# A graph layer of two attention matrices: the diagonal tiles with one pass less by transposition, and own memory for the next batch's input tiles

## The chip, the cores and the metric

The kernel runs on one core of a Trainium2 chip. The metric is the device time of one execution in microseconds (us), lower is better. Before the change it was 1257.91 us, the median of three runs (1257.22 to 1258.41).

## The reference, cut to what matters

For each of 8 batches, N = 1024 rows and D = 512 features:

```
h   = relu(layernorm(x))
z_l = h @ W_lang.T ;  z_g = h @ W_grav.T ;  v = h @ W_V.T
A_l = max(zn @ zn.T, 0) * not_eye                   zn = z_l / |z_l|
A_g = exp(-max(sq + sq.T - 2 z_g @ z_g.T, 0) / (2 sigma^2)) * not_eye
K_m = (A_m * adj) / row sums                        for m in (l, g)
out = x + ((w K_l + (1 - w) K_g) @ v) @ W_O.T
```

Both products z @ z.T are symmetric, and `sq` and `|z_l|^2` are their diagonals. The results are f32.

## The kernel before, in words

Each f32 operand is held as two f16 planes, a high one (HI) and a low one (LO), and a product of two of them is three passes of f16 matmuls: `PASSES` = high x high, high x low, low x high. N is cut into T = 8 tiles of 128 rows, D into KC = 4 chunks of 128. W_V and W_O are multiplied into one matrix at the start (pieces "vo"), so that only three weight products stay: z for both matrices and v.

A batch is a list of pieces that `order(last)` writes out, and every engine walks the same list with semaphore waits between them:

- **diag**, 4 pieces: the 8 + 8 diagonal tiles (128 x 128) of both products, four tiles a piece; each tile takes 4 chunks x 3 passes = 12 matmuls of 128 columns. ScalarE copies them into `tri` (L656), VectorE sums each tile's diagonal into `sq` (L895), GpSimd takes the square roots (L573, `nrm`), VectorE makes the factors `col`, TensorE transposes them into a row (`colT`), and the row goes to DRAM and back into `rows`, spread over all partitions (`write_row`, `load_rows`).
- **v**, 8 pieces of 12 matmuls of 512 columns. ScalarE writes the high plane, VectorE the low one.
- **off**, the blocks right of the diagonal (20 pieces of 12 matmuls of 128 to 512 columns), which VectorE finishes with `col` and `rows` (L916, `finish`).
- **h**, 8 tiles of the next batch, with no TensorE work: statistics (VectorE), the factors of the normalisation (GpSimd), the relu (ScalarE L601), high and low plane into `hn` (L610, L763), and a DMA transposition into `hT`.
- the **aggregates**: 8 rows of K times v (L1149), between them the 16 **z** pieces of the next batch.

TensorE writes diag, v, off and z pieces into a ring of four PSUM banks (0 to 3). A piece waits until the piece four places ahead of it has been taken out. Banks 4 to 7 hold the aggregates, and `colT`.

Before the first batch stands a head, written out in the list `head` with the bank of each piece: transposed weights, the product vo, and h and z of batch 0. `first_pe` is TensorE's order of it.

`hn` lies in the memory of `kn`, and the tiles of x, `xl`, in that of `KT`; the aggregates use both. So the load of the next x waits for the first diag piece, and row 0's `kn` is written only when all 8 transpositions of h have landed (`high_row`).

## Time and profile before

| what | value |
|---|---|
| median of three runs | 1257.91 us |
| profiled execution's own time / its span | 1256.9 us / 1255.0 us |
| TensorE (PE) busy | 1240.1 us, 99% of the span, granted clock 1.00 |
| VectorE (DVE) / ScalarE (ACT) / GpSimd (POOL) busy | 66% / 42% / 22% |
| chain that ended last | PE 88%, DVE 5%, DMA 2%, ACT 2% |

A matmul's row in the profile gives its latency; since matmuls are pipelined, what one costs is the distance from its start to the start of the next. An engine's idle time matters only where TensorE then waits for it.

### The profile page before, as it was taken

The page shows a single profiled execution, that of the slowest core. Times are in us where ns is not written, and L with a number is a line of the kernel's source. Part 1 is how long each engine was busy: PE and PEld are TensorE (multiplying, and loading weights), DVE is VectorE, ACT ScalarE, POOL GpSimd, SP SyncE. Part 2 cuts the span into 40 slices and gives each one's busy share as a digit, 9 for nine tenths or more (in the row PEclk, how much of TensorE's full clock was granted, in tenths as well). Part 3 has the DMA queues.
Part 4 walks back from the last instruction along what each step waited for, and adds up shares of the span by engine and source line. Part 5 has one row for each costly group of instructions (what it writes and reads, how often), then busy time and mean ns, then how long its engine had stood idle before and what let it go on. Part 6 is the DMA issues. An engine that isn't in the chain of part 4 may idle for free.

```text
span 1255.0 us, 19606 instructions
## 1 busy us (share of the span) xinstructions
PE 1240.1 (99%) x7475; PEld 656.1 (52%) x7475; DVE 824.3 (66%) x2009; ACT 528.2 (42%) x769; POOL 276.4 (22%) x585
## 2 busy tenths in 40 slices
PE   7999999999999999999999999999999999999998
PEld 4465544655446554555446454465544655446653
DVE  5456776477754777457864678647876377763785
ACT  4334445244534345343462534524355244531331
POOL 3013231132402223032230313113222132400000
PEclk9999999999999999999999999999999999999999
DMA  6016478364874559653695637845478364971157
GB/s 252 1 34 139 89 182 184 108 151 97 196 177 119 121 111 206 153 145 76 139 205 164 120 82 164 192 133 139 89 171 198 99 144 101 201 180 61 51 114 189
DMA packets 337022, 171.76 MB, mean 137 GB/s; under 512 B 300960, under 2 KB 301088, under 8 KB 335904
## 3 DMA queue, kind: packets, MB, share of 16 engines
q1 hardware_dynamic: 336928, 170.51, 57.8%
q8 instruction: 59, 0.97, 0.3%
q14 instruction: 35, 0.29, 0.1%
HBM read 79.69 MB, written 16.84 MB: 77 GB/s over the span
## 4 chain that ended last, share of the span: by engine, by line
PE 88%; DVE 5%; issue 2%; DMA 2%; ACT 2%; SPq 0%; POOLq 0%; POOL 0%; ACTq 0%; DVEq 0%
PE bank L1011 66%; PE bank L1149 21%; DMA tri<-in_L_gnn_W_lang_dram 1%; DMA planeT<-plane 1%; ACT mask_g L720 1%; DVE mask_g L866 1%; ACT mask_l L720 0%; ACT mask_l L725 0%; PE bank L998 0%; DVE zT L757 0%; DVE mask_l L866 0%; DVE mask_g L855 0%; DMA adjm<-in_adj_dram 0%; DVE mask_l L855 0%; DVE xr L984 0%
## 5 line engine op out<-in xcount | busy, mean ns | idle before, releaser
L1011 PE MATMUL bank<-zT 128*128 128x128 f16 (+3 forms) x3456 | 380.2, 272 | 0.0
L1011 PE MATMUL bank<-hT,W 128*128 128x512 f16 x1536 | 341.6, 379 | 0.0
L1011 PEld LDWEIGHTS bank<-zT 128*128 128x128 f16 x3456 | 258.8, 98 | 123.6 <-DVE tri L916 0.3
L1149 PE MATMUL bank<-v,KT 128*128 128x512 f16 x1152 | 256.2, 379 | 0.3 <-DMA KT<-rows 0.3
L1011 PEld LDWEIGHTS bank<-hT,W 128*128 128x128 f16 x1536 | 150.1, 98 | 178.8 <-issue 0.6
L567 POOL COPY plane<-tri 128x256 uint16<-128x256 uint16 (+3 forms) x182 | 143.3, 823 | 258.6 <-DMA planeT<-plane 216.0
L1149 PEld LDWEIGHTS bank<-v,KT 128*128 128x128 f16 x1152 | 112.6, 98 | 135.8 <-issue 1.1
L725 ACT ACTIVATE mask_l<-mask_l,wr 128x1024 f32<-128x1024 f32 x64 | 73.4, 1147 | 231.3 <-DVE wr L875 231.3
L1011 PE MATMUL bank<-W,hT 128*128 128x512 f16 x768 | 168.4, 379 | 0.0
L757 DVE TENSOR_TENSOR zT<-bank,zT 128x512 f16<-128x512 f32 x128 | 87.3, 686 | 95.1 <-ACT zT L596 95.1
L880 DVE SCALAR_TENSOR_TENSOR mask_l<-mask_g,wr,mask_l 128x1024 f32<-128x1024 f32 x64 | 86.8, 1357 | 52.1 <-ACT mask_l L725 51.4
L1011 PEld LDWEIGHTS bank<-W,hT 128*128 128x128 f16 x768 | 74.8, 98 | 87.3
L916 DVE SCALAR_TENSOR_TENSOR tri<-bank,col,rows 128x512 f32<-128x512 f32 (+3 forms) x160 | 91.7, 586 | 40.1 <-PE bank L1011 39.6
L596 ACT ACTIVATE zT<-bank 128x512 f16<-128x512 f32 x128 | 70.1, 580 | 86.9 <-PE bank L1011 86.9
L552 POOL TENSOR_SCALAR_AFFINE_SELECT adjm<-adjm 128x128 f32<-128x128 f32 x64 | 27.5, 431 | 346.1 <-DMA adjm<-in_adj_dram 346.1
L734 ACT ACTIVATE tri<-tri,beta 128x1024 f32<-128x1024 f32 (+3 forms) x64 | 49.5, 774 | 115.9 <-DVE tri L916 115.8
L1149 PE MATMUL bank<-v,rows 128*128 128x512 f16 x384 | 85.5, 379 | 1.1 <-DVE xr L984 1.1
L984 DVE SCALAR_TENSOR_TENSOR xr<-bank,vun,xr 128x512 f32<-128x512 f32 x64 | 47.7, 745 | 56.4 <-PE bank L1149 43.6
L720 ACT ACTIVATE mask_l<-planeT 128x256 uint16<-128x256 uint16 (+6 forms) x49 | 65.9, 1346 | 26.2 <-DMA planeT<-plane 26.2
L757 DVE TENSOR_TENSOR v<-bank,v 128x512 f16<-128x512 f32 x64 | 43.9, 686 | 47.3 <-ACT v L596 47.3
L601 ACT ACTIVATE KT<-KT,ln 128x512 f32<-128x512 f32 x56 | 45.4, 812 | 63.3 <-POOL ln L539 62.6
L656 ACT ACTIVATE tri<-bank 128x128 f32<-128x128 f32 x128 | 25.1, 283 | 96.5 <-PE bank L1011 96.5
(96 smaller groups left out, 999.6 us busy)
## 6 DMA issues: line engine op xcount, KB each, us to landing
adjm<-in_adj_dram SPq DMA_DIRECT2D x64, 512.0 KB, 3.8
xr<-in_x_dram SPq DMA_DIRECT2D x64, 256.0 KB, 3.0
out_dram<-xr SPq DMA_DIRECT2D x64, 256.0 KB, 2.3
KT<-in_x_dram SPq DMA_DIRECT2D x56, 256.0 KB, 4.1
rows<-row_dram SPq DMA_DIRECT2D x8, 1024.0 KB, 5.5
v<-in_x_dram SPq DMA_DIRECT2D x4, 512.0 KB, 9.5
tri<-in_L_gnn_W_O_dram SPq DMA_DIRECT2D x4, 256.0 KB, 3.4
tri<-in_L_gnn_W_V_dram SPq DMA_DIRECT2D x4, 256.0 KB, 4.9
```

What stands on the lines that cost most here:

```text
L567: ins = nc.gpsimd.tensor_copy(planes_of(plane, m, i)[:, :, j:j + n, :], words)
L596: nc.scalar.activation(split_target(kind, k, HI), split_source(kind, where), ACT.Copy).then_inc(hi_ready[kind], 1)
L601: nc.scalar.activation(t, t, ACT.Relu, bias=ln[:, i, 3:4], scale=ln[:, i, 1:2]).then_inc(h_ready, 1)
L720: nc.scalar.activation(halves(masked(m, i)[:, 0:i * P].bitcast(U16).rearrange("p (j f) -> p j f", j=i)), planes_of(planeT, m, i), ACT.Copy ...
L725: nc.scalar.activation(masked(L, i), masked(L, i), ACT.Copy, scale=wr[:, i % 2, L:L + 1]).then_inc(lscaled, 1)
L734: nc.scalar.activation(t, t, ACT.Exp, scale=beta[:, 0:1]).then_inc(exp_ready, 1)
L757: nc.vector.tensor_tensor(split_target(kind, k, LO), split_source(kind, where), split_target(kind, k, HI), ALU.subtract).then_inc(lo_ready ...
L880: nc.vector.scalar_tensor_tensor(masked(L, i), masked(G, i), wr[:, i % 2, G:G + 1], masked(L, i), ALU.mult, ALU.add).then_inc(k_ready, 1)
L916: return nc.vector.scalar_tensor_tensor(tri_at(m, i, j, n), src, col[:, m, i:i + 1], rows[:, m, j * P:(j + n) * P], op, op)
L984: nc.vector.scalar_tensor_tensor(xr[:, i % 2, :], product_bank(i, last)[:, :], vun[:, 0:1], xr[:, i % 2, :], ALU.mult, ALU.add).then_inc(o ...
L1011: last = nc.tensor.matmul(dst, lhs(pl), rhs(pr), start=at == 0, stop=at == n - 1)
L1149: last = nc.tensor.matmul(product_bank(i, last_batch)[:, :], KT_of[i % KN][:, pl, j, :], v[:, pr, j, :], start=at == 0, stop=at == T * len ...
```

## The change

1. **Diagonal tiles.** The pass low x high of a diagonal tile is the transpose of its pass high x low. So TensorE does high x high into the ring bank (`EQUAL`) and high x low into a bank of 4 to 7 (`CROSS`, `cross_bank`); ScalarE copies both out (the second into `mask_l`), TensorE transposes the second (`turn`, one piece later), GpSimd adds the untransposed one to the tile and VectorE the transposed one (`add_turned`), and only then come the diagonal sums (`squares`). The last turn stands ahead of v piece 1. `colT` moves from v piece 3 to 5 (last batch: 2 to 3).
2. **Own memory.** `hn` and `xl` get memory of their own, and two waits go (`full["diag"]` on SyncE, `hT_landed` in `high_row`). The h tiles move: `H_AT` puts tile 0 behind v piece 3, ..., tile 4 behind v 7, and tiles 5, 6, 7 behind off pieces 0, 2, 3. `ROW_WRITE` is 2, and `load_rows` follows `write_row` at once. The z pieces go by halves of N, so that the first eight need only h tiles 0 to 3.
3. **Head.** h tiles 2 and 3 stand within the last vo piece (between its second and third matmul), h 4 to 7 and the weights of `w1` in other places, in other banks.

TensorE's rows for the diag pieces of the second batch, before (bank0 to bank3 are the ring, zT0 and zT1 the two matrices, W2 the v weights):

```order
L1011 MATMUL bank0<-zT0 128x128 x48
L1011 MATMUL bank1<-zT0 128x128 x48
L1011 MATMUL bank2<-zT1 128x128 x48
L1011 MATMUL bank3<-zT1 128x128 x48
L1011 MATMUL bank0<-W2,hT 128x512 x12
```

and now (L1040 with `ident` is a transposition):

```order
L1053 MATMUL bank0<-zT0 128x128 x16
L1053 MATMUL bank7<-zT0 128x128 x16
L1053 MATMUL bank1<-zT0 128x128 x16
L1053 MATMUL bank6<-zT0 128x128 x16
L1040 MATMUL bank7<-ident,mask_l 128x128 x4
L1053 MATMUL bank2<-zT1 128x128 x16
L1053 MATMUL bank5<-zT1 128x128 x16
L1040 MATMUL bank6<-ident,mask_l 128x128 x4
L1053 MATMUL bank3<-zT1 128x128 x16
L1053 MATMUL bank4<-zT1 128x128 x16
L1040 MATMUL bank5<-ident,mask_l 128x128 x4
L1053 MATMUL bank0<-W2,hT 128x512 x12
```

A piece is 32 matmuls of 128 columns where it was 48, and four transpositions of f32 tiles follow, one piece late.

ScalarE's rows where v ends and off begins, before (L596 takes v pieces 6 and 7, L610 and L601 are the high plane and the relu of h tiles, L734 the exponential of row 0):

```order
L596 ACTIVATE v<-bank 128x512 [waits v_full]
L610 ACTIVATE kn<-KT 128x512 [waits h_ready,hT_landed0]
L601 ACTIVATE KT<-KT,ln 128x512 [waits ln_ready]
L596 ACTIVATE v<-bank 128x512 [waits v_full]
L610 ACTIVATE kn<-KT 128x512 [waits h_ready,hT_landed1]
L601 ACTIVATE KT<-KT,ln 128x512 [waits ln_ready]
L610 ACTIVATE kn<-KT 128x512 [waits h_ready,hT_landed0]
L601 ACTIVATE KT<-KT,ln 128x512 [waits ln_ready]
L610 ACTIVATE kn<-KT 128x512 [waits h_ready,hT_landed1]
L734 ACTIVATE tri<-tri,beta 128x1024 [waits off_done]
```

and now (L623 takes v piece 7, L637 and L628 are of h tiles 4 to 7, L760 is the exponential):

```order
L623 ACTIVATE v<-bank 128x512 [waits v_full]
L637 ACTIVATE hn<-xl 128x512 [waits h_ready,hT_landed0]
L628 ACTIVATE xl<-xl,ln 128x512 [waits ln_ready]
L637 ACTIVATE hn<-xl 128x512 [waits h_ready,hT_landed1]
L628 ACTIVATE xl<-xl,ln 128x512 [waits ln_ready]
L637 ACTIVATE hn<-xl 128x512 [waits h_ready,hT_landed0]
L628 ACTIVATE xl<-xl,ln 128x512 [waits ln_ready]
L760 ACTIVATE tri<-tri,beta 128x1024 [waits off_done]
L637 ACTIVATE hn<-xl 128x512 [waits h_ready,hT_landed1]
```

Tile 4 stood behind v piece 6 and now stands behind v piece 7, and tile 7 now stands behind the exponential of row 0.

The diff, cut to its core:

```diff
...
 PASSES = ((HI, HI), (HI, LO), (LO, HI))
+EQUAL, CROSS = ((HI, HI),), ((HI, LO),)
...
     V_LATE = 4
-    H_BEHIND = 2
-    COLT_AT = {False: 3, True: 2}
+    H_AT = {("v", 3): 0, ("v", 4): 1, ("v", 5): 2, ("v", 6): 3, ("v", 7): 4, ("off", 0): 5, ("off", 2): 6, ("off", 3): 7}
+    COLT_AT = {False: 5, True: 3}
...
                 seq.append(("v", k))
-                if k >= H_BEHIND:
-                    seq.append(("h", k - H_BEHIND))
+                if ("v", k) in H_AT:
+                    seq.append(("h", H_AT["v", k]))
             seq.append(("off", k))
-            if not last and k < H_BEHIND:
-                seq.append(("h", T - H_BEHIND + k))
+            if not last and ("off", k) in H_AT:
+                seq.append(("h", H_AT["off", k]))
...
         return [2 * s + 1] if s < T - 1 else [ZT - 1] if s == T else []
-    ROW_WRITE = 1
+    ROW_WRITE = 2
...
         colT_bank = kv_bank
+        cross_bank = bank[:PM - 1:-1]
...
         XL = 4
-        hn = kn[:, :, :].rearrange("p a n -> p (a n)").rearrange("p (i f) -> p i f", i=2)
-        xl = KT[:, :, :, :, :].rearrange("p a q j n -> p (a q j n)").bitcast(F32).rearrange("p (t d) -> p t d", t=XL)
+        hn = sb("hn", [P, 2, 2 * D], F16)
+        xl = sb("xl", [P, XL, D])
...
             return [((kind, k), n) for k, n in zip(ks, banks)]
-        head = pieces("wo", range(KC), (4, 5, 6, 7)) + pieces("vo", (0, 1), (4, 5)) + pieces("mx", (0,), (6,)) + \
-            pieces("w0", range(KC), (0, 1, 2, 3)) + pieces("h", (0, 1), (4, 5)) + pieces("vo", (2,), (6,)) + \
-            pieces("h", (2, 3), (4, 5)) + pieces("vo", (3,), (7,)) + \
-            [piece for k in range(KC - 1) for piece in pieces("z", (k,), (k,)) + pieces("h", (4 + k,), (4 + k,))] + \
-            pieces("z", (KC - 1,), (KC - 1,)) + pieces("mx", (1,), (7,)) + pieces("h", (T - 1,), (7,)) + pieces("w1", range(KC), (4, 5, 6, 7)) + \
-            pieces("z", range(KC, 3 * KC), (0, 1, 2, 3) * 2) + pieces("mx", (2,), (4,)) + pieces("z", range(3 * KC, ZT), (0, 1, 2, 3))
+        head = pieces("wo", range(KC), (4, 5, 6, 7)) + pieces("vo", (0, 1), (4, 5)) + pieces("mx", (0,), (7,)) + \
+            pieces("w0", range(KC), (0, 1, 2, 3)) + pieces("h", (0, 1), (4, 5)) + pieces("vo", (2,), (6,)) + pieces("h", (2, 3), (4, 5)) + pieces("vo", (3,), (7,)) + \
+            pieces("z", (0, 1), (0, 1)) + pieces("mx", (1,), (6,)) + pieces("w1", (0, 1), (7, 4)) + pieces("z", (2,), (2,)) + \
+            pieces("w1", (2, 3), (5, 6)) + pieces("z", (3,), (3,)) + pieces("h", (4, 5), (7, 4)) + pieces("z", (4,), (0,)) + \
+            pieces("h", (6,), (5,)) + pieces("z", (5,), (1,)) + pieces("h", (7,), (6,)) + pieces("z", range(6, 3 * KC), (2, 3, 0, 1, 2, 3)) + \
+            pieces("mx", (2,), (4,)) + pieces("z", range(3 * KC, ZT), (0, 1, 2, 3))
         first_pe = first[:at] + first[at + 1:at + 1 + KC] + first[at:at + 1] + first[at + 1 + KC:]
+        within_vo = [("h", 2), ("h", 3)]
+        first_pe = [piece for piece in first_pe if piece not in within_vo]
...
             return tri[:, m, at:at + n * P]
+        def diag_tiles(k):
+            m, i0 = k * HB // T, k * HB % T
+            return [i0 + (i if i0 < T // 2 else HB - 1 - i) for i in range(HB)]
+        def diag_at(k):
+            m, tiles = k * HB // T, diag_tiles(k)
+            first, step = tile_at(tiles[0], tiles[0]), tile_at(tiles[1], tiles[1]) - tile_at(tiles[0], tiles[0])
+            return tri[:, m, :].rearrange("p (t f) -> p t f", t=TILES)[:, first:first + (HB - 1) * step + 1:step, :]
+        def cross_at(k):
+            return mask_l[:, 1 + k // HALF, k % HALF * BANK:(k % HALF + 1) * BANK]
+        def four(ap):
+            return ap.rearrange("p (i f) -> p i f", i=HB)
         def z_tile(k):
-            return k // (KC * HALF), k % KC, k // KC % HALF
+            return k // KC % 2, k % KC, k // (2 * KC)
...
                 if not last:
-                    sp.wait_ge(full["diag"], nth(DG, b, 0))
                             write_row(b)
+                            load_rows(b)
                         transpose_h(b, i)
-                        if i == ROW_WRITE:
-                            load_rows(b)
...
             def batch(b, last):
-                pool.wait_ge(sq_ready, nth(1, b, 0))
+                for k in range(DG):
+                    pool.wait_ge(cross_copied, nth(DG, b, k))
+                    pool.wait_ge(diag_copied, nth(DG, b, k))
+                    nc.gpsimd.tensor_tensor(diag_at(k), diag_at(k), four(cross_at(k)), ALU.add).then_inc(diag_added, 1)
+                pool.wait_ge(sq_ready, nth(2, b, 0))
...
                     act.wait_ge(full["diag"], nth(DG, b, k))
-                    m, i0 = k * HB // T, k * HB % T
-                    for i in range(HB):
-                        ins = nc.scalar.activation(tri_at(m, i0 + i, i0 + i, 1), where["diag", k][0][:, i * P:(i + 1) * P], ACT.Copy)
-                    ins.then_inc(diag_copied, 1)
+                    nc.scalar.activation(diag_at(k), four(where["diag", k][0][:, :]), ACT.Copy).then_inc(diag_copied, 1)
+                    act.wait_ge(cross_full, nth(DG, b, k))
+                    nc.scalar.activation(cross_at(k), cross_bank[k][:, :], ACT.Copy).then_inc(cross_copied, 1)
...
                 act.wait_ge(k_ready, nth(T, b, i))
-                if i == 0 and not last:
-                    for k in range(2):
-                        act.wait_ge(hT_landed[k], landed(b, T - 1))
...
                 steps[1] = 0
-                for m in (L, G):
-                    for i in range(T):
-                        if i % HB == 0:
-                            dve.wait_ge(diag_copied, nth(DG, b, (m * T + i) // HB))
+                def add_turned(k):
+                    dve.wait_ge(diag_added, nth(DG, b, k))
+                    dve.wait_ge(turned, nth(DG, b, k))
+                    nc.vector.tensor_tensor(diag_at(k), four(cross_bank[k][:, :]), diag_at(k), ALU.add).then_inc(diag_whole, 1)
+                def squares(k):
+                    m = k * HB // T
+                    dve.wait_ge(diag_whole, nth(DG, b, k))
+                    for i in diag_tiles(k):
                                                              accum_out=sq[:, m, i:i + 1])
-                    if m == L:
+                    if k % 2 == 1:
                         ins.then_inc(sq_ready, 1)
+                add_turned(0)
+                for k in range(1, DG - 1):
+                    add_turned(k)
+                    squares(k - 1)
                 low("v", b, 0, where["v", 0][0])
+                add_turned(DG - 1)
+                squares(DG - 2)
                 nc.vector.tensor_scalar(col[:, L, :], nrm[:, :], wun[:, L:L + 1], None, ALU.mult)
+                low("v", b, 1, where["v", 1][0])
+                squares(DG - 1)
+                dve.wait_ge(sq_ready, nth(2, b, 1))
                 nc.vector.tensor_scalar_mul(col[:, G, :], sq[:, G, :], 0.5).then_inc(col_ready, 1)
-                low("v", b, 1, where["v", 1][0])
...
                 return last
-            pe.wait_ge(ident_ready, 1)
-            for kind, k in first_pe:
+            def head_bank(kind, k):
                 where, before = FIRST[kind, k]
                 if before:
                     freed, base = HEAD_FREED[before[0]]
                     pe.wait_ge(freed, base + before[1] + 1)
+                return where
+            pe.wait_ge(ident_ready, 1)
+            for kind, k in first_pe:
+                where = head_bank(kind, k)
...
                                                 start=f == 0, stop=f == KC - 1)
+                        if k == KC - 1 and f == 1:
+                            for _, t in within_vo:
+                                h_piece(0, t, head_bank("h", t), x0[:, t, :])
...
                 if kind == "z":
+                    if k in (0, 2 * KC):
+                        pe.wait_ge(lo_ready["h"], T // 2 if k == 0 else T)
                     if k in (0, KC):
-                        pe.wait_ge(lo_ready["h"], T // 2 if k == 0 else T)
-                    if k in (0, 2 * KC):
...
                             last.then_inc(raw_full, 1)
+                def turn(k):
+                    pe.wait_ge(cross_copied, nth(DG, b, k))
+                    for i in range(HB):
+                        last = transpose(cross_bank[k][:, i * P:(i + 1) * P], cross_at(k)[:, i * P:(i + 1) * P])
+                    last.then_inc(turned, 1)
...
                         m, i0 = k * HB // T, k * HB % T
-                        if i0 == 0:
-                            pe.wait_ge(lo_ready["z"], nth(ZT, b, (m + 1) * ZT // 2 - 1))
-                        for i in range(HB):
-                            last = gram(m, i0 + i, i0 + i, 1, bank_[:, i * P:(i + 1) * P])
+                        pe.wait_ge(lo_ready["z"], nth(ZT, b, i0 // HB * 2 * KC + m * KC + KC - 1))
+                        tiles = diag_tiles(k)
+                        for i, t in enumerate(tiles):
+                            last = gram(m, t, t, 1, bank_[:, i * P:(i + 1) * P], EQUAL)
                         last.then_inc(full["diag"], 1)
+                        if b > 0:
+                            pe.wait_ge(out_ready, nth(T, b - 1, T // 2 + k))
+                        else:
+                            pe.wait_ge(wall_ready, 3)
+                        for i, t in enumerate(tiles):
+                            last = gram(m, t, t, 1, cross_bank[k][:, i * P:(i + 1) * P], CROSS)
+                        last.then_inc(cross_full, 1)
+                        if k > 0:
+                            turn(k - 1)
+                    if (kind, k) == ("v", 1):
+                        turn(DG - 1)
...
                     if not last_batch:
-                        if k == 0:
+                        if k in (0, 2 * KC):
                             for j in range(2):
-                                pe.wait_ge(hT_landed[j], landed(b, T - 1))
+                                pe.wait_ge(hT_landed[j], landed(b, T // 2 - 1 if k == 0 else T - 1))
...
```

## Rows read from the trace of the kernel before

**Rows 1.** The page: busy time of TensorE, and its granted clock in 40 slices.
```profile
PE 1240.1 (99%) x7475; PEld 656.1 (52%) x7475; DVE 824.3 (66%) x2009; ACT 528.2 (42%) x769; POOL 276.4 (22%) x585
...
PEclk9999999999999999999999999999999999999999
```

**Rows 2.** TensorE in order of time, second batch: start us, duration us, what.
```profile
226.99 10.88 PE L1011 MATMUL bank<-zT 128*128 128x128 f16 x192
237.71 7.93 PE L1011 MATMUL bank<-W,hT 128*128 128x512 f16 x36
245.48 0.27 PE L998 MATMUL bank<-ident,col 128*16 128x128 f32 x1
...
258.54 36.60 PE L1011 MATMUL bank<-zT 128*128 128x512 f16 x240
...
377.86 2.34 PE L1011 MATMUL bank<-zT 128*128 128x128 f16 x39
```

**Rows 3.** TensorE in order of time, head of the kernel; brackets: idle before, releaser.
```profile
14.79 1.91 PE L998 MATMUL bank<-ident,tri 128*128 128x128 f32 x16
16.54 0.27 PE L998 MATMUL bank<-ident,wide 128*128 128x128 f32 x1
...
18.07 3.70 PE L1060 MATMUL bank<-mask_l,tri 128*128 128x512 f32 x8 [0.39 <-DVE wall L801]
22.95 0.66 PE L998 MATMUL bank<-ident,v 128*128 128x128 f32 x4 [1.19 <-DVE hT L757]
24.35 0.66 PE L998 MATMUL bank<-ident,v 128*128 128x128 f32 x4 [0.74 <-DVE hT L757]
...
28.28 2.75 PE L1011 MATMUL bank<-hT,W 128*128 128x512 f16 x12
...
41.73 0.66 PE L998 MATMUL bank<-ident,v 128*128 128x128 f32 x4 [1.50 <-DVE wall L801]
```

**Rows 4.** VectorE in the head: the low plane of h tile 3.
```profile
26.65 0.69 DVE L757 TENSOR_TENSOR hT<-bank,hT 128x512 f16<-128x512 f32 x1
```

**Rows 5.** Stages: length, busy of PE, PEld, DVE, ACT, POOL, clock, DMA share, GB/s.
```profile
1200.80:1224.30 23.50, 21.45 (x123) 12.53 (x122) 21.62 (x57) 8.57 (x9) 0.88 (x3) 1.00 0.60 134
```

**Rows 6.** All engines in order of time, from 60 us: ScalarE behind the last z.
```profile
76.17 2.55 ACT L647 ACTIVATE W<-mask_g,wsc 128x512 f16<-128x512 f32 x4
```

**Rows 7.** Groups by line, shapes apart: busy us, mean ns, idle before.
```profile
L624 ACT ACTIVATE mask_g<-bank 128x512 f32<-128x512 f32 x4 | 2.4, 599 | 3.3 <-PE bank L1060 3.3
...
L567 POOL COPY plane<-tri 128x1024 uint16<-128x1024 uint16 x56 | 69.0, 1239 | 191.5 <-DMA planeT<-plane 191.5
L552 POOL TENSOR_SCALAR_AFFINE_SELECT adjm<-adjm 128x128 f32<-128x128 f32 x64 | 27.5, 431 | 346.1 <-DMA adjm<-in_adj_dram 346.1
L573 POOL TENSOR_TENSOR nrm<-sq,half_pos 128x8 f32<-128x8 f32 x8 | 13.3, 1658 | 192.8 <-DVE mask_l L895 192.8
```

**Rows 8.** All engines in order of time, second batch, v into off.
```profile
242.08 0.81 ACT L601 ACTIVATE KT<-KT,ln 128x512 f32<-128x512 f32 x1 [3.39 <-POOL ln L539]
...
249.65 0.37 SPq L429 DMA_DIRECT2D row_dram<-colT  x1
...
253.22 0.35 SPq L434 DMA_DIRECT2D rows<-row_dram  x1
...
254.16 1.35 SPq L387 DMA_TRANSPOSE hT<-kn  x1
...
260.68 0.63 ACT L610 ACTIVATE kn<-KT 128x512 f16<-128x512 f32 x1 [3.00 <-DMA hT<-kn]
...
266.13 0.74 DVE L916 SCALAR_TENSOR_TENSOR tri<-bank,col,rows 128x512 f32<-128x512 f32 x1
```

More of the change, by code:

```diff
@@ L237, in gnn_kernel @@
         lo_ready = {k: sem(f"{k}_lo") for k in ("v", "h", "z")}
+        cross_full, cross_copied, turned = sem("cross_full"), sem("cross_copied"), sem("turned")
+        diag_added, diag_whole = sem("diag_added"), sem("diag_whole")
         diag_copied, off_done = sem("diag_copied"), sem("off_done")
@@ L639, in _ @@
                     make_h(0, k + 2, x0[:, k + 2, :])
-                if (kind, k) == ("z", KC):
+                if (kind, k) == ("z", 2 * KC):
                     act.wait_ge(gs_loaded, 32)
@@ L1003, in free_of, with product @@
                 pe.wait_ge(FREED[kind], nth(COUNT[kind], batch_of(kind, b) + back, k))
[L1005 to L1007 removed]
+            def product(dst, pairs, passes=PASSES):
+                n = len(pairs) * len(passes)
                 at = 0
                 for lhs, rhs in pairs:
[L1010 removed]
+                    for pl, pr in passes:
                         last = nc.tensor.matmul(dst, lhs(pl), rhs(pr), start=at == 0, stop=at == n - 1)
@@ L1030, in v_piece, with gram @@
                 last.then_inc(full["v"], 1)
-            def gram(m, i, j, n, dst):
+            def gram(m, i, j, n, dst, passes=PASSES):
                 return product(dst, [(lambda p, c=c: zT[m][:, p, c, i * P:(i + 1) * P],
-                                      lambda p, c=c: zT[m][:, p, c, j * P:(j + n) * P]) for c in range(KC)])
+                                      lambda p, c=c: zT[m][:, p, c, j * P:(j + n) * P]) for c in range(KC)], passes)
             def transpose_weights(w, k, where):
```

11 lines of the change are left out of this document (5 added, 6 removed).

## The prediction

> **What bounds the kernel now.** I read the page first: TensorE is busy 1240.1 of 1255.0 us, with its clock at full grant in every slice [rows 1], and the chain that ended last is 88% TensorE. Then TensorE in order of time: the reader should see that a steady batch has no hole. The second batch runs from 226.99 to 377.86 us, 150.87 us, and its diag stage is 237.71 - 226.99 = 10.72 us for 192 matmuls, so 55.8 ns each [rows 2]. The holes are in the head: waits of 0.39, 1.19, 0.74 and 1.50 us are of the kind that this change touches [rows 3]. So this is a kernel in which a matmul less is time less, for as long as the ring of four banks never has to wait for another engine. The working goes by the profiled execution (1256.9 us; the median of the runs is 1.0 us above it).
>
> **Diagonal tiles, TensorE's side.** Per batch 16 tiles x 4 chunks x 1 pass = 64 matmuls of 128 columns go: 64 x 55.8 ns = 3.57 us. Added are 16 transpositions of f32 tiles. A row gives each some 270 ns, but that is latency: 16 stand from 14.79 to 16.54 us, 1.75 us, 109 ns from start to start, and the f16 matmuls behind them are not held up [rows 3]. So 3.57 - 1.75 = 1.82 us a batch, and x 8 = **14.6 us less**. The granted clock stays at 1.00 in a stretch of the last batch with over 40 such transpositions, also with short waits [rows 5].
>
> A page speaks against it: the Trainium skill ("TensorE: Matmul & The Clock Gate", Part 4: PE-mode transpose) gives about 275 ns for a transposition within a kernel and says that transpositions don't count as activity for the clock. At 275 ns the 128 of them would cost 35 us and the change would lose. The trace disagrees with both halves, by 109 ns and the clock of 1.00.
>
> **Diagonal tiles, the other engines.** I count from the start of a diag stage. TensorE is through diag at 8.5 us (10.7 before), reaches v4 at 19.3, colT at 21.9, off0 at 29.8 and off4 at 38.8 (off0 to off3 are 24 matmuls of 512 and 24 of 384 columns, 9.1 us).
> - ScalarE: two copies of 128x512 a piece at 0.60 us [rows 7], 1.2 us in the 2.2 us that TensorE needs for a piece. A turn waits for a copy that ended about a microsecond earlier. Nothing on the path, except in batch 0: there ScalarE still writes the high v weights for 2.55 us from 76.17, and first waits for it to end 3.25 us after the last z [rows 6]. The first turn is due at 3.57 and gets its copy at about 4.6: **+1.0 us**, once.
> - GpSimd: four adds of 128x512 f32. No row shows one. Nearest below: the copy of as many bytes, 1.24 us; above: the affine select at 431 ns for 128 columns, 1.72 us for 512 [rows 7]. I take 1.3, by the copy. The last add starts at 8.9 and ends at 10.2; then `nrm` takes 1.66 [rows 7], to about 12.1. The Trainium skill ("GPSIMD Engine Reference", 3.1 Elementwise) has 2.6 cycles per element for a two-input add, from which I estimate 1.2 us; the sum would be the same.
> - The first relu of the next batch (it waited 3.39 us for GpSimd before [rows 8]) is ready at 13.7, and high v0 stands behind it, so v0's low plane ends at 15.8; v4 wants the bank at 19.3. Cover 3.5 us.
> - VectorE has four adds more (0.7 us each), split around low v0 and low v1. Behind low v0: add 0.7, squares 0.9, three small ones 0.7, low v1 0.7, squares 0.9, so `col` is ready at 19.9, for colT at 21.9. Cover 2.0 us. In the last batch there are no statistics in between and `col` comes at 16.8, but TensorE is at v3 at 16.7: **+0.2 us**.
>
> **Own memory and h tiles.** Both dropped waits were not on TensorE's path (it has no hole), so they give nothing themselves; what counts is whether the later h tiles delay off. VectorE does h4 before it finishes off0, and TensorE's off4 waits for off0's bank. Before: rows were requested at 253.22, the transposition behind that request at 254.16 let ScalarE go on only at 260.68, 6.5 us later, and off0 was finished at 266.8 [rows 8], 39.8 us after the start of the batch, against off4's need at 40.6: cover 0.8 us. Now: h0 stands one v piece later, but v itself is 2.2 us earlier. colT leaves ScalarE at 25.9 (behind the relus of h1 and h2), the row is written at 26.3, rows are requested about 2.6 to 3.6 us later (3.57 before, 249.65 to 253.22), say 28.9, the third transposition goes at 29.6 and lands after 6.5, at 36.1. Then high 0.6, low 0.7, statistics 0.9, the diagonal tile 0.3, off0 0.7: 39.3, against 38.8. That is a wait of some 0.4 us. Behind the waiting off4 stand only off5 and later pieces; off8 needs off4's finish, and between them VectorE now also waits for h7, whose ScalarE part stands behind the 1.15 us exponential of row 0; by the same walk off4 is done at 47.2 and off8 is due at 47.2, level. Bounds: 0 (each step may be 0.5 us shorter, and the ring absorbs it) and 1.4 a batch (row write at its longest, 3.6 us, on top). I take the walk, 0.4 x 7 batches = **+2.8 us**. The z pieces by halves only loosen a wait.
>
> **Head.** mx0 in another bank frees vo2 from its 0.39 us wait. With half of vo3 (1.8 us) ahead of h2, h2 is due at 23.1 and finds its bank (free at 22.95): the 1.19 us go. h3 still starts at 24.35, as its bank comes free only then; the second half of vo3 ends at 26.6. z0 needs the low plane of h3, which ends at 27.3 [rows 4], as ScalarE's and VectorE's chains of h tiles are bound by themselves, so z0 starts at about 27.4 instead of 28.28: 0.9 us. The wait of 1.50 for mx1's result goes, since a z piece stands behind each pair of w1: **-2.4 us**. Bounds 0 and -3.8 (all four waits).
>
> **Sum.** 1256.9 - 14.6 + 1.0 + 0.2 + 2.8 - 2.4 = 1243.9 us of its own, with the 1.0 us to the median **1244.9 us**.
>
> **Rivals.**
> 1. *The ring waits more in off.* If the third transposition lands later than the 6.5 us, or its request slips, each microsecond is one on TensorE in 7 batches, since the cover is used up. For: the same stretch had only 0.8 us of cover, and VectorE has 2.8 us more work per batch. Against: x is now requested earlier, so less traffic meets the rows. At 1 to 2 us a batch instead of 0.4: 1249 to 1256.
> 2. *GpSimd's add is slow: slower than before.* Place: `diag_added`, for which VectorE waits. Above 2.1 us an add the four are serial, from 2.8 us on; at 2.8 us each they end at 14.0, `col` at 23.8 and colT waits 1.9 us; that is the point from which the gain of 15.8 us is gone. At 3.2 us each: `col` at 25.4, 3.5 us x 8 = 28 us, so 1269. For: `nrm` shows that GpSimd can need 1.66 us for 8 columns. Against: that is a power; copies and selects are at 1.2 to 1.7 [rows 7].
> 3. *A transposition costs its latency*, 0.27 us, since each group stands alone between f16 matmuls: 128 x 0.27 = 34.6 against 28.6 us saved, so 1265. This is the page's rule as a mechanism. Against: 109 ns [rows 3].
> 4. *The low x high pass hides nothing and gives nothing*: the waits take exactly what the pass gives, as the ring is bound by VectorE in v and off. Then about 1257. VectorE is at 66% with holes, so I doubt it.
> 5. *No wait arises in off and the head gives all*: 1256.9 - 14.6 + 1.2 - 3.8 + 1.0 = 1240.7.
>
> **Numbers.** My forecast (waits in off of 0 to 0.8 us a batch, 1241.5 to 1248) 70%; rival 1, 15%; rival 5 or better, 7%; rival 4, 3%; rivals 2 and 3, 5% together. The range reaches from rival 5 into rival 1: 1240.7 to 1252. A measurement tells 0.2% (2.5 us) from no change: faster 0.92, same 0.03, slower 0.05.
>
> **What would show it.** Between the first diag matmul and v0, 8.5 to 8.9 us instead of 10.7, of it 109 ns per transposition; GpSimd's add at 1.2 to 1.7 us; a hole of about 1 us ahead of the first turn of batch 0 and none ahead of others; z0 at about 27.4 and the first diag at about 73.1 us; a steady period of 149.0 us plus the wait ahead of off4. Wrong it would be if transpositions stood 270 ns apart, if colT waited for `col`, or if off4 to off8 waited over 1 us a batch.

## The result, and the profile after

The changed kernel takes 1242.80 us (median of 4 runs, 1241.47 to 1243.87), the kernel before in the same series 1258.16 us (4 runs, 1257.22 to 1259.60). The ratio is 0.9877, with a 95% interval of 0.9865 to 0.9888: 15.4 us faster. The forecast was 1244.9 us in a range of 1240.7 to 1252.

The profiled execution took 1241.47 us, its span is 1239.8 us. The page of the kernel after, to be held against [rows 1]:

```profile
PE 1227.7 (99%) x7091; PEld 642.5 (52%) x7091; DVE 846.7 (68%) x2041; ACT 541.6 (44%) x705; POOL 312.0 (25%) x617
...
PEclk9999999999999999999999999999999999999999
...
PE 94%; DMA 2%; DVE 1%; issue 1%; ACT 1%; SPq 0%; POOL 0%; POOLq 0%; DVEq 0%
```

TensorE is busy 12.4 us less, and the chain that ended last is TensorE's for 94% instead of 88%. The second batch in order of time on TensorE (start, duration, line, operation, count; in brackets the idle time before it and what ended it), to be held against [rows 2]:

```profile
223.76 3.74 PE L1053 MATMUL bank<-zT 128*128 128x128 f16 x64
227.34 0.61 PE L1040 MATMUL bank<-ident,mask_l 128*128 128x128 f32 x4
227.78 1.95 PE L1053 MATMUL bank<-zT 128*128 128x128 f16 x32
229.57 0.60 PE L1040 MATMUL bank<-ident,mask_l 128*128 128x128 f32 x4
230.01 1.95 PE L1053 MATMUL bank<-zT 128*128 128x128 f16 x32
231.79 0.61 PE L1040 MATMUL bank<-ident,mask_l 128*128 128x128 f32 x4
232.24 2.75 PE L1053 MATMUL bank<-W,hT 128*128 128x512 f16 x12
234.83 0.60 PE L1040 MATMUL bank<-ident,mask_l 128*128 128x128 f32 x4
235.26 10.52 PE L1053 MATMUL bank<-W,hT 128*128 128x512 f16 x48
```

The reader is to look at starts, not at durations. A group of four transpositions has a duration of 0.61 us, but the matmul behind it starts 227.78 - 227.34 = 0.44 us later: 110 ns each. From the first diag matmul to v0 it is 232.24 - 223.76 = 8.48 us (10.72 before). The batch starts 149.06 us ahead of the next (372.82), against 150.87: 1.81 us a batch.

Where the 15.2 us of the span (1255.0 to 1239.8) went, by the first diag matmul of each batch: the stretch ahead of the first w0 transposition +2.2; from there to the first diag matmul 60.68 to 56.95, -3.7; batch 0 151.52 to 149.79, -1.7; batches 1 to 6 905.21 to 894.87, -10.3; the last batch and the end -1.6.

All of TensorE's waits in the kernel after (total, times, longest, in us):

```profile
PE bank L1040 <- DMA tri<-in_L_gnn_W_O_dram: 3.7, 1, 3.7
PE bank L1040 <- DVE mask_l L887: 1.2, 1, 1.2
PE bank L1217 <- DVE xr L1026: 1.2, 1, 1.2
PE bank L1040 <- DVE v L783: 0.8, 1, 0.8
PE bank L1053 <- issue: 0.7, 1, 0.7
PE bank L1040 <- ACT mask_l L689: 0.5, 1, 0.5
PE bank L1053 <- DVE tri L958: 0.2, 1, 0.2
PE bank L1040 <- DVE hT L783: 0.2, 1, 0.2
```

The forecast had a wait for the finish of off0 (the row of `tri`) in each of seven batches, 2.8 us. Here it is 0.2 us. But it does not stay so from one execution to the next, as the first experiment shows.

### The profile page after: what moved, and what is told of

Same layout as the page of the kernel before. It is cut to its first block, busy times and chain, and to the rows that moved or that the text cites. A ratio compares the mean times of both kernels' runs of the same rounds, so it can differ in the third digit from the quotient of the medians.

```text
span 1239.8 us, 18925 instructions
## 1 busy us (share of the span) xinstructions
PE 1227.7 (99%) x7091; PEld 642.5 (52%) x7091; DVE 846.7 (68%) x2041; ACT 541.6 (44%) x705; POOL 312.0 (25%) x617
## 4 chain that ended last, share of the span: by engine, by line
PE 94%; DMA 2%; DVE 1%; issue 1%; ACT 1%; SPq 0%; POOL 0%; POOLq 0%; DVEq 0%
PE bank L1053 66%; PE bank L1217 26%; PE bank L1040 2%; PE bank L1107 1%; DMA hT<-hn 1%; DMA adjm<-in_adj_dram 0%; DMA tri<-in_L_gnn_W_O_dram 0%; DMA row_dram<-colT 0%; DVE xr L1026 0%; DVE W L814 0%; SPq L412 0%; ACT W L680 0%; DVE hn L789 0%; DVE v L783 0%; DVE hT L783 0%
## 5 line engine op out<-in xcount | busy, mean ns | idle before, releaser
L1053 PE MATMUL bank<-zT 128*128 128x128 f16 (+3 forms) x2944 | 354.3, 282 | 0.2 <-DVE tri L958 0.2
L1053 PEld LDWEIGHTS bank<-zT 128*128 128x128 f16 x2944 | 231.3, 98 | 124.3 <-DVE tri L958 1.3
L623 ACT ACTIVATE zT<-bank 128x512 f16<-128x512 f32 x128 | 70.3, 582 | 88.6 <-PE bank L1053 88.6
L760 ACT ACTIVATE tri<-tri,beta 128x1024 f32<-128x1024 f32 (+3 forms) x64 | 49.3, 771 | 89.2 <-DVE tri L958 89.1
L598 POOL TENSOR_TENSOR tri<-tri,mask_l 128x512 f32<-128x512 f32 x32 | 41.4, 1297 | 174.6 <-ACT mask_l L689 174.6
L628 ACT ACTIVATE xl<-xl,ln 128x512 f32<-128x512 f32 x56 | 45.4, 810 | 74.3 <-POOL ln L562 74.2
```

The source lines that it names most:

```text
L623: nc.scalar.activation(split_target(kind, k, HI), split_source(kind, where), ACT.Copy).then_inc(hi_ready[kind], 1)
L628: nc.scalar.activation(t, t, ACT.Relu, bias=ln[:, i, 3:4], scale=ln[:, i, 1:2]).then_inc(h_ready, 1)
L760: nc.scalar.activation(t, t, ACT.Exp, scale=beta[:, 0:1]).then_inc(exp_ready, 1)
L1053: last = nc.tensor.matmul(dst, lhs(pl), rhs(pr), start=at == 0, stop=at == n - 1)
```

## The experiments

My theory was the prediction's own: the time is TensorE's count of matmuls and transpositions at their start-to-start time, plus few waits; the places of h, `col` and colT are there to keep waits away. The rivals: own memory or the places give a part of the gain; the head gives more or less than its holes.

The results, each against runs of the kernel before on the same chip (ratio with its 95% interval):

| kernel | us | ratio to before |
|---|---|---|
| changed kernel again | 1242.57 | 0.9878 (0.9864 to 0.9893) |
| shared memory again | 1242.44 | 0.9875 (0.9861 to 0.9889) |
| h at its old places | 1253.70 | 0.9965 (0.9951 to 0.9979) |
| turn in f16 | 1235.23 | 0.9819 (0.9805 to 0.9832) |
| three passes again | 1256.39 | 0.9981 (0.9971 to 0.9990) |
| turns done twice | 1256.00 | 0.9977 (0.9968 to 0.9987) |
| turn at once | 1272.53 | 1.0111 (1.0093 to 1.0128) |
| old head | 1249.00 | 0.9922 (0.9901 to 0.9943) |
| old head and old z order | 1245.91 | 0.9901 (0.9884 to 0.9917) |
| diagonal change alone | 1280.78 | 1.0186 (1.0165 to 1.0206) |
| the same, colT later | 1272.74 | 1.0121 (1.0106 to 1.0136) |
| GpSimd's add twice | 1266.38 | 1.0074 (1.0053 to 1.0095) |

### The changed kernel again

No edit. 

> The changed kernel once more, on the same chip as the three below, as their measure. Its runs so far have a median of 1242.8 us (1241.5 to 1243.9). In the profile: steady period 149.06 us; first w0 transposition between 14.8 us (as in the kernel before) and 17.0 us (as in the changed kernel's first profile). If that start varies from execution to execution, it explains the spread of 2.4 us; if it is a property of the changed kernel, it is 17.0 again.

Measured: 1242.57 us, the profiled execution 1244.7. The first w0 transposition starts at 15.14 us and not at 17.02; in the profiles of the eleven other kernels below it starts anywhere from 15.07 to 17.28. So the +2.2 us of the budget above is no property of the change. But two batches of this execution are long, 151.51 and 150.74 us, and each holds one long wait (a third batch has one of 0.46 us):

```profile
711.92 27.53 PE L1053 MATMUL bank<-zT 128*128 128x512 f16 x192 [2.27 <-DVE tri L958]
...
862.66 27.53 PE L1053 MATMUL bank<-zT 128*128 128x512 f16 x192 [1.51 <-DVE tri L958]
```

That is off4 waiting for the finish of off0, the wait of the prediction. Followed back in the first of the two: ScalarE's high plane of h4 waits for the DMA transposition of an earlier h tile.

```profile
708.76 0.63 ACT L637 ACTIVATE hn<-xl 128x512 f16<-128x512 f32 x1 [6.92 <-DMA hT<-hn]
```

The third transposition of the batch was issued at 699.96, so it let ScalarE go on 8.8 us later. In the second batch of the first profile it was 5.9 us (253.13 to 259.05), and there is no wait. off4 is due at 670.66 + 38.8 = 709.5, and off0's finish begins at 711.12.

The second long batch has another cause. There the transposition lets ScalarE go on after 6.4 us (852.14 to 858.52), as in batches with little or no wait. But VectorE, between h4's low plane and off0's finish, waits for the load of the x tile of h5:

```profile
860.77 0.69 DVE L797 BATCH_NORM_STATS2 stats<-xl 128x6 f32<-128x512 f32 x1 [0.90 <-DMA xl<-in_x_dram]
```

And the rows were requested 3.47 us after the row's write (848.21 to 851.68), against 2.86 in the second batch of the first profile. So what makes off4 wait is DMA in both, but not always the transposition.

### Shared memory again, and the old places of h

```diff
-        hn = sb("hn", [P, 2, 2 * D], F16)
-        xl = sb("xl", [P, XL, D])
+        hn = kn[...]    # as before, with the wait of SyncE for the first diag piece
+        xl = KT[...]    # and that of ScalarE's first row copy for the last h transposition
```

> The changed kernel, but x and h of the next batch lie again in the memory of the row copies, with the two waits that go with it (x is requested when the first diag piece is full; ScalarE's first row copy waits for the last h transposition). Theory: both waits are off TensorE's path, so within 1 us of the changed kernel (1242.8). Rival: own memory is a part of the gain, since x then lands earlier and leaves the rows' transfer alone; with the landing of the third transposition back at 6.5 us instead of 5.9 and the request 0.5 us later, off4 waits 0.4 to 1.0 us x 7: 1245.6 to 1250.

Measured: 1242.44 us, no difference. Own memory gives nothing by itself, as the prediction said. The profile has the same kind of wait for `tri`, 2.0 us in all, 1.6 of it once, behind a third transposition that let ScalarE go on 8.1 us after its issue (699.68 to 707.80).

```diff
-    H_AT = {("v", 3): 0, ("v", 4): 1, ... ("off", 0): 5, ("off", 2): 6, ("off", 3): 7}
+    H_AT = {("v", 2): 0, ("v", 3): 1, ... ("v", 7): 5, ("off", 0): 6, ("off", 1): 7}
```

> The changed kernel with the next batch's h tiles behind v2 to v7, off0 and off1, as before, and not behind v3 to v7, off0, off2 and off3. Theory: the low v chain of VectorE and the late col are the reason for the later places: h0 behind v2 puts a low h plane (0.7 us) and statistics ahead of low v3, cover 3.5 us, so no wait in v; the row's write stands behind h transpositions 0 and 1 on SyncE and colT is later than h1, so h transpositions 2 and 3 come no earlier. Then within 1 us of 1242.8. Rival: h7 behind off1 instead of off3 puts it ahead of off4's finish, off0 is finished after off4 is due, 0.5 to 1 us x 7: 1246 to 1250.

Measured: 1253.70 us, 11.1 more, above both theories. TensorE in the second batch, then VectorE in the stretch that it waits for:

```profile
262.63 2.12 PE L1053 MATMUL bank<-zT 128*128 128x384 f16 x12 [0.47 <-DVE v L783]
265.32 4.07 PE L1053 MATMUL bank<-zT 128*128 128x512 f16 x24 [0.57 <-DVE tri L958]
```

```profile
260.48 0.69 DVE L789 TENSOR_TENSOR hn<-xl,hn 128x512 f16<-128x512 f32 x1 [4.41 <-ACT hn L637]
261.09 0.69 DVE L797 BATCH_NORM_STATS2 stats<-xl 128x6 f32<-128x512 f32 x1
...
261.91 0.66 DVE L783 TENSOR_TENSOR v<-bank,v 128x512 f16<-128x512 f32 x1
```

The same late transposition now holds h4 ahead of the planes of v7, not behind them: VectorE sits idle 4.41 us and then writes the low v7 at 261.91, whose bank an off piece wants. Two chains wait instead of one (9.8 us in the profile: `tri` 5.1, `v` 4.7). I had argued the places from the order of SyncE's queue alone. So the later places of h are what makes this change work; they save no work, they put the wait for the DMA where the ring of banks can take it.

### The turn: once, twice, at once, and in f16

Three passes again, the rest of the change kept:

```diff
-   last = gram(m, t, t, 1, bank_[...], EQUAL)     # then CROSS into its own bank, turn, adds
+   last = gram(m, t, t, 1, bank_[...], PASSES)
```

> The changed kernel with the diagonal tiles by three passes of matmuls again: no cross bank, no turns, no adds on GpSimd and VectorE. Head, own memory and places of h stay changed. Theory: this takes back 1.82 us x 8 = 14.6 us and the wait of 0.5 us ahead of the first turn, so 1242.8 + 14.1 = 1256.9 at most, 1.3 us below the kernel before; the head's 3.7 us would then be offset by the later start seen in one execution (2.2 us), so 1254.5 to 1257. Rival: the diag pass gives only a part, and own memory and places give the rest: then under 1252.

Measured: 1256.39 us. A batch without waits is 150.87 us again, to the hundredth; in the profiled execution two of the first seven are so, and in the other five off waits for `tri`, 3.6 us in all. The pass is 1.04% of the time (0.9981 - 0.9877), 13.1 us of the 15.4. What is left of the change without it, 0.9981 of the kernel before, is worth 2.4 us.

```diff
-   for i in range(HB):
+   for i in [i for _ in range(2) for i in range(HB)]:
        last = transpose(cross_bank[k][...], cross_at(k)[...])
```

> Every turn of a cross bank is done twice (the second writes the same again), 128 f32 transpositions more. Theory: 109 ns each, +14.0 us, 1256.8; VectorE gets each turned bank 0.44 us later, which its cover of 2.0 us ahead of col takes. Rival: a transposition costs more once it stands in longer rows, or the clock's grant falls in some slice: up to 270 ns each, +35 us, 1277.

Measured: 1256.00 us. A batch without waits is 150.81 us, 1.75 more for 16 transpositions: 109.4 ns each. The clock is granted in full in every slice.

```diff
-   if k > 0:
-       turn(k - 1)
+   turn(k)
```

> Turn k stands right behind cross product k, not behind cross product k + 1. Theory: TensorE then waits for ScalarE's copies each time: the diag copy (0.60) is done beside the cross product (0.9), then semaphore, the cross copy 0.60 and semaphore, about 0.8 to 1.0 us per turn, 32 turns: +26 to +32 us, 1269 to 1275. Rival: the wait is taken out of later ones (the ring would have waited for the same copies), so less than half of it, under 1257.

Measured: 1272.53 us, by the theory. TensorE in the second batch:

```profile
228.13 1.95 PE L1053 MATMUL bank<-zT 128*128 128x128 f16 x32
230.76 0.66 PE L1040 MATMUL bank<-ident,mask_l 128*128 128x128 f32 x4 [0.69 <-ACT mask_l L689]
231.26 1.95 PE L1053 MATMUL bank<-zT 128*128 128x128 f16 x32
```

From one piece to the next it is 3.13 us (231.26 - 228.13); with the turn one piece later it is 2.22 (230.01 - 227.78). So 0.91 us x 32 = 29 us, of which the trace calls 0.69 idle. The rest is overlap that is lost: 0.16 us at the end of the last matmul (a row of 1.95 us, behind which a busy TensorE starts the next after 1.79) and 0.06 us in the turn (0.50 instead of 0.44 to the next start).

Last, the turn as a plain f16 matmul. ScalarE writes low x high as f16, the identity is f16; low x high is itself the small term.

```diff
-   return mask_l[:, 1 + k // HALF, ...]
+   return mask_l[:, 1 + k // HALF, ...].bitcast(F16)[:, 0:BANK]
...
-   last = transpose(cross_bank[k][...], cross_at(k)[...])
+   last = nc.tensor.matmul(cross_bank[k][...], cross_at(k)[...], ident16[:, :], start=True, stop=True)
```

> ScalarE copies low x high as f16, and TensorE turns it by a plain f16 matmul with an f16 identity instead of an f32 transposition; the rest is the changed kernel. Theory: an f32 transposition stands 109 ns from the next, a 128-column f16 matmul 55.8 ns, so 128 x 53 ns = 6.8 us less than the changed kernel, 1236.0. Rival A: the start-to-start time is set by something that f16 shares (the load of the weights, the group of four), then 1242.8 as the changed kernel. Rival B: off0's finish at t = 38.4 does not move with TensorE, while off4 is due 0.9 us earlier, at 37.9: waits of 0.4 us x 7 come back, 1239.

Measured: 1235.23 us (1234.67 to 1236.54), 7.3 less than the changed kernel beside it; the theory had 6.8. TensorE in the second batch:

```profile
225.26 0.39 PE L1164 MATMUL bank<-ident,mask_l 128*128 128x128 f16 x4
225.48 1.95 PE L1056 MATMUL bank<-zT 128*128 128x128 f16 x32
```

Four turns in 0.22 us, 55 ns each; a batch without waits is 148.18 to 148.22 us, 0.87 less. The wait of rival B did not come in this execution (0.2 us in all).

### The head

```diff
-   head = ... pieces("z", (0, 1), (0, 1)) + pieces("mx", (1,), (6,)) + pieces("w1", (0, 1), (7, 4)) + ...
-   within_vo = [("h", 2), ("h", 3)]
+   head = ...      # the list of before
+   within_vo = []
```

> The changed kernel with the head of before (banks and order up to the first diag piece). Theory by the comparison of the two traces from the first w0 transposition to the first diag matmul (60.68 against 56.95 us): +3.7 us, 1246.5. Rival by the prediction: +2.4 us, 1245.2. Second rival: the later start of the first w0 transposition (17.02 against 14.79) belongs to the changed head, so only 1.5 us are gained net: 1244.3.

Measured: 1249.00 us, 6.4 more than the changed kernel and above all three theories. The edit was not a clean undo, and TensorE's rows in the head show why:

```profile
42.51 2.23 PE L1040 MATMUL bank<-ident,tri 128*128 128x128 f32 x16
46.80 22.57 PE L1053 MATMUL bank<-hT,W 128*128 128x512 f16 x96 [2.07 <-DVE W L814]
```

The z pieces of the changed kernel want w1 after four of them, and in the old list w1 comes just ahead: a new wait of 2.07 us. And the 96 matmuls take 22.57 us instead of 20.88 in the kernel before. The granted clock in stretches of 2 us tells why (busy time, clock):

```profile
44.00:46.00 2.00, 0.66 (x4) 1.00 0.00 0
46.00:48.00 2.00, 1.20 (x5) 0.89 0.01 4
48.00:50.00 2.00, 2.00 (x6) 0.50 0.00 0
50.00:52.00 2.00, 2.00 (x9) 0.75 0.00 0
```

After two holes, of 1.50 us ahead of 42.01 and of 2.07 us, TensorE runs at its lower level (1.2 GHz) for some 3 us: 1.7 us more. So I took back the order of the z pieces too (`z_tile` and the waits that go with it):

> The changed kernel with the head of before and, this time, the order of the z pieces of before too (all of the language ones first, by both halves of the tokens). Theory: the run with the old head alone had a new wait of 2.07 us for the low w1 and 1.7 us at the lower clock behind it (96 matmuls in 22.57 instead of 20.88 us), as the new z order wants w1 after four z pieces and not after eight; both go here. From the first w0 transposition to the first diag matmul 60.7 us as in the kernel before (63.7 with the old head alone, 57.0 in the changed kernel), total 1242.6 + 3.7 = 1246.3. Rival: the z order by halves is itself worth something in the steady batches (it wants h7 four z pieces later), then over 1248; second rival, by the prediction's 2.4 us for the head: 1245.0.

Measured: 1245.91 us, 3.3 more than the changed kernel by the medians and 2.9 by the ratios (0.9901 and 0.9878), whose intervals overlap. The traces settle it: here the first w0 transposition starts at 15.80 us and the first diag matmul at 75.79; with the changed head and w0 at 15.78 and 15.81 us (f16 turn, shared memory) it is at 72.73 and 72.75. Batches without waits are 149.06 us, so the order of z by itself gives nothing there. The head is worth 3.0 us.

The head's longest wait in the kernel before stood behind mx1. Its row, 1.78 us ahead of the h tile at 41.73 in [rows 3]:

```profile
39.95 0.27 PE L998 MATMUL bank<-ident,wide 128*128 128x128 f32 x1
```

### The diagonal change alone

The kernel before with nothing but the new diagonal pass (its copies, adds and squares with it), h and colT where they were:

```diff
     COLT_AT = {False: 3, True: 2}     # kept
...
+    EQUAL, CROSS, turn, add_turned, squares as in the changed kernel
```

> The kernel before with the low x high pass by transposition alone: no new head, no own memory, h tiles and colT where they were (colT ahead of v3, in the last batch ahead of v2). Theory: 14.6 us go, but col comes at t = 19.9 with colT due at 16.7 (in the last batch 16.8 against 14.3), so 3.2 us x 7 + 2.5 are given back, 25 us: 1258.2 - 14.6 + 25 = 1268, slower than the kernel before. Rival: the later waits absorb it (the ring in off waits less), then 1244 to 1250. The difference to the changed kernel tells what the places of colT and h are worth.

Measured: 1280.78 us: 22.7 us *slower* than the kernel before. TensorE in the second batch, and the granted clock behind the hole:

```profile
241.66 5.34 PE L1053 MATMUL bank<-W,hT 128*128 128x512 f16 x24
250.17 0.38 PE L1040 MATMUL bank<-ident,col 128*16 128x128 f32 x1 [3.17 <-DVE col L951]
250.34 8.01 PE L1053 MATMUL bank<-W,hT 128*128 128x512 f16 x30
```

```profile
249.00:250.00 1.00, 0.00 (x0) 0.85 0.00 0
250.00:251.00 1.00, 0.83 (x3) 0.50 0.00 0
251.00:252.00 1.00, 1.00 (x3) 0.50 0.00 0
252.00:253.00 1.00, 1.00 (x4) 0.50 0.41 85
253.00:254.00 1.00, 1.00 (x6) 0.94 0.95 178
```

The wait for `col` is the 3.2 us that I expected, 24.6 us in all. What I had not counted is the clock: granted at half behind the hole, it costs 1.5 us in this batch (30 matmuls of 512 columns in 8.01 us, at 216 ns they would be 6.5). It does so in six of the eight batches, 1.4 to 2.9 us each (the 60 matmuls behind colT take 14.46 to 15.98 us there), together 10.5 us. In the first batch the same hole of 3.17 us has no such effect: the clock stays at 1.00 and the 60 matmuls take 13.11 us. Behind the 2.46 us of the last batch it stays too. From start to start seven of the eight holes cost 3.33 us each and the last 2.6, 25.9 in all, and turn 0 of batch 0 0.7. So 25.9 + 10.5 + 0.7 - 14.6 = +22.5 us, and +22.7 was measured.

With colT ahead of v5, as in the changed kernel, but h and the row's write as before:

```diff
-    COLT_AT = {False: 3, True: 2}
+    COLT_AT = {False: 5, True: 3}
```

> As the kernel with the diagonal change alone, but colT ahead of v5 (last batch v3), as in the changed kernel; the row's write stays ahead of h transposition 1 on SyncE, the h tiles stay behind v2 to v7, off0, off1. Theory: no wait for col, but h transpositions 1 and later wait on SyncE for the row's write (colT copied at about t = 24), and with h7 behind off1 off0 is finished late, as in the run with the earlier h places (+11 us against the changed kernel): 1258.2 - 14.6 + 11 = 1254.6, or more. Rival: places of h cost nothing here since own memory is not taken either: 1246 to 1248.

Measured: 1272.74 us. No wait for `col`, but 19.2 us for low planes of v, in 12 waits. On SyncE's queue the row's write, which needs colT, stands ahead of h transposition 1:

```profile
252.00 1.23 SPq L410 DMA_TRANSPOSE hT<-kn  x1
...
257.39 0.34 SPq L452 DMA_DIRECT2D row_dram<-colT  x1
257.85 1.23 SPq L410 DMA_TRANSPOSE hT<-kn  x1
```

The second transposition goes 5.9 us after the first, ScalarE waits for it ahead of the planes of v, and TensorE's off piece waits 2.06 us at 267.27, again with the clock behind it at 0.59. The expectation, 1254.6 us with +11 us for early h, was too low by 18 us. So colT, the row's write and the places of h have to move together; I did not run them one by one in every combination.

### GpSimd's add twice

```diff
+   nc.gpsimd.tensor_tensor(four(spare_add[:, :]), diag_at(k), four(cross_at(k)), ALU.add)
    nc.gpsimd.tensor_tensor(diag_at(k), diag_at(k), four(cross_at(k)), ALU.add)
```

> Ahead of each of GpSimd's adds it adds the same operands once more into memory of its own, so a piece costs it 2.6 us and not 1.3. Theory: its four pieces are then serial, the last ends at about t = 13.3 and not 10.2; col comes 3.1 us later, at t = 23.0 against colT's 21.9: 1.1 us x 7; last batch 3.1 us; and off0's finish follows, up to 0.4 us x 7 more: +11 to +14, 1254 to 1257. Rival: GpSimd has cover enough, so under +3 us, 1245.5.

Measured: 1266.38 us, 23.8 more than the changed kernel and not 11 to 14. The four pieces are serial as expected (the last ends at 242.4, t = 12.7). TensorE's waits of the kinds in question, in the profiled execution:

```profile
PE bank L1057 <- DVE tri L962: 12.0, 7, 3.1
PE bank L1044 <- DVE col L955: 8.6, 8, 1.8
PE bank L1057 <- DVE v L787: 2.7, 6, 1.9
```

The waits for `col` are below the 10.8 us that I expected. What I priced wrongly is the wait ahead of off4 for off0's finish: 12.0 us and not up to 2.8. In the second batch ScalarE copies colT out at t = 28.3, in the changed kernel at t = 25.2 (257.95 - 229.68 and 248.96 - 223.76), so the row and the transposition behind it leave 3.1 us later, while TensorE itself was only 1.5 us later when it made colT (t = 23.3 against 21.9). The 2.7 us for low planes of v I had not expected at all.

The delay of `col` has two parts, as VectorE and GpSimd side by side show:

```profile
238.62 1.34 DVE L932 SCALAR_TENSOR_TENSOR mask_l<-tri,ident 128x128 f32<-128x128 f32 x1
...
239.89 1.34 DVE L932 SCALAR_TENSOR_TENSOR mask_l<-tri,ident 128x128 f32<-128x128 f32 x1
```

```profile
238.49 1.32 POOL L602 TENSOR_TENSOR tri<-tri,mask_l 128x512 f32<-128x512 f32 x1
239.77 1.31 POOL L601 TENSOR_TENSOR spare_add<-tri,mask_l 128x512 f32<-128x512 f32 x1
```

GpSimd's adds follow each other without a gap, and besides VectorE's squares wait for them. A square of 128 columns takes 0.28 us alone. Here each ends just after one of GpSimd's adds does (239.96 after 239.81, 241.23 after 241.08): one square per add. Rival 2 of the prediction had a right place and too low a price: it charged colT's wait alone, and not the row's way to off4.

## Why the prediction was right, and where its steps were off

- **Diagonal tiles, TensorE.** Expected 109 ns per transposition and 1.82 us a batch; measured 110 ns, 1.81 us, and from both sides 1.75 us per 16 (turns twice) and 13.1 us for the whole pass (three passes again). Shown. Rival 3 does not hold, and with twice as many transpositions the clock stays at full grant. That says nothing of transpositions alone: all of these stand in groups of four to eight between matmuls. The rule weighed with it (the Trainium skill, "TensorE: Matmul & The Clock Gate", Part 4: PE-mode transpose) gives a duration where this sum needs a start-to-start time.
- **Turn 0 of batch 0.** Expected 1.0 us. The wait is 0.53 us, and the diag stage of batch 0 is 83.18 - 73.97 = 9.21 us, 0.73 more than a steady one. W2 ended 3.24 us after the last z, as in the walk; but ScalarE's two copies stand 0.48 us from start to start, while I took their duration of 0.60 for each.
- **`col` and colT.** `col` starts at 243.55, t = 19.8, expected 19.9; colT at 245.62, t = 21.9. The cover of 2.0 us is real: moved away, it becomes a wait of 3.2 us.
- **GpSimd's add** takes 1.27 us in the median, 1.73 at the longest (expected 1.3). The prediction priced VectorE's squares as if GpSimd did not touch them; one of them is 0.97 us instead of 0.28 in each of two pieces a batch. The cover ahead of low v0 took it. Rival 2's price (1.9 us for colT at 2.8 us an add) leaves out off4: at 2.6 us a piece the wait ahead of off4 was the larger one, 12.0 us against 8.6.
- **The wait ahead of off4.** This is the term that was mis-sized: 0.4 us x 7 = 2.8. By batch it is either nothing or 0.2 to 2.3 us, according to how long DMA takes: the third transposition let ScalarE go on 5.9 to 8.8 us after its issue (I took 6.5 for all), and in the batch with the wait of 1.51 us the load of an x tile, which the walk did not have at all, was 0.90 us late. The sum was 0.2, 4.2, 0.2 and 2.0 us in four profiled executions (twice changed, f16 turn, shared memory). Why these times vary I have not shown.
- **Head.** Expected -2.4 us, with the first diag matmul at 73.1. The two profiles give 60.68 to 56.95 us from the first w0 transposition, -3.7, but that is not a like comparison: the two start it at 14.79 and 17.02 us, and of a later start a part can be taken by waits that get shorter (with the old head 60.68 us behind a start at 14.79, 59.99 behind one at 15.80). At the same start of w0 the head gives 3.0 us (75.79 against 72.73 and 72.75). z0 was right (27.51 in the second execution, forecast 27.4). The term mis-sized is the wait for mx1. I took its idle time of 1.50 us, but from mx1 (the row shown under "The head") to the h tile behind it [rows 3] were 1.78 us, where without a wait it takes 0.11 (33.99 to 34.10 after), so 1.67 went. Besides, the 16 transpositions of w1 took 2.07 us behind that wait (42.22 to 44.29) and take 0.88 for 8 now (34.10 to 34.98), 0.3 us less for 16.
- **The sum.** Own time 1243.9 us forecast; 1241.5 and 1244.7 in two profiled executions. In the first, off gave back 0.5 us instead of 2.8, and start and head together 1.5 instead of 2.4; in the second, the six batches behind the first are 5.0 us over 6 x 149.06 by waits in off, and start and head gave 2.8. The range held both. The centre rested on a fixed landing time that is in truth spread, so that the second lies 0.8 us from the forecast is in part luck: its waits in off are 2.2 us more than the term, while the head gave more and turn 0 cost less than theirs.

## To carry to other kernels

Where TensorE has no holes, price an instruction by its start-to-start time, and a piece of work moved onto it by the narrowest type that it can bear: the same turn costs 110 ns in f32 and 55 in f16. A saving on the engine that bounds the kernel is kept only if what hangs behind it (here a column, a DMA queue's order, the next batch's tiles) is moved along; without that the kernel was 23 us slower. And a hole of 2 us and more is to be priced with the clock that may fall behind it. When an engine off the path becomes slower, follow its result beyond the first engine that waits for it: here the larger wait stood two steps on, behind a DMA.

## What the runs showed of the hardware

- **The clock.** Behind a hole of 3.17 us it was granted at half (1.2 GHz) for 3 to 6 us, 1.4 to 2.9 us lost, in six batches of the diagonal change alone; in the first batch of the same execution it stayed at 1.00 behind the same 3.17 us. It also fell behind one of 3.15 us (GpSimd's add twice: 192 matmuls in 29.22 us instead of 27.53), behind one of 2.07 us that followed another of 1.50 us (0.50 in the slice 48 to 50), and, in the run with colT later, behind one of 2.06 us after a steady stretch (0.59 from 267.27 to 270.00), though not behind its holes of 1.80 to 1.97 us. Behind holes of 2.27 us in the changed kernel (1.00 from 710 to 718) and of 2.17 and 2.28 us in GpSimd's add twice it did not fall. So the length of the hole alone does not decide it; what does I cannot tell from these runs.
- **VectorE beside GpSimd.** A VectorE operation with both inputs in the shared on-chip memory waits while GpSimd's add runs: 1.34 instead of 0.28 us with GpSimd always busy, 0.97 when it starts within one add. VectorE's add of the turned bank, which reads one operand from a bank, kept its 0.69 us beside GpSimd's add (230.28 beside 230.44), and statistics (one input) their 0.68 beside GpSimd's `nrm` (234.65 beside 234.80). The Trainium skill ("SBUF — State Buffer", Terms) says that the two share a port pair which one instruction holds to its end, and ("GPSIMD Engine Reference", 1. Specifications) that it concerns VectorE instructions with two SBUF inputs; the trace agrees, 1.34 against 0.28 us.
- **A wait costs more than its idle time.** The turn done at once shows 0.69 us idle and costs 0.91.
- **The first w0 transposition** starts at 14.8 to 17.3 us from execution to execution. Ahead of it stand the f32 matmuls for the product of W_V and W_O. Between 9 and 13 us four of them start in each microsecond of the second execution of the changed kernel, and only two or three in the first, both with the clock shown as granted in full. Why is open. With the changed head, all of the delay beyond 15.8 us reaches the first diag matmul: it comes 56.94 to 56.95 us behind w0 for starts from 15.78 to 17.28 us. Below that a part is absorbed: 57.52 us behind a start at 15.14.
